# A gated cross-attention layer with mixture-of-experts: search steps from a table, the first expert's late second chunk, the last wait on another queue, and bf16 operands for seven counting rounds

## The chip, the core and the metric

One core of a Trainium2 chip. The metric is device time in microseconds (us) of one launch. TensorE is PE in the profile (its weight loads PEld), VectorE is DVE, ScalarE is ACT, GpSimd is POOL and SyncE is SP. A "q" behind an engine's name (POOLq) is its sequencer: waits, branches, drains, DMA issues.

## The reference

```python
x = x + tanh(g_xattn[0]) * xattn(layernorm(x), ctx, ctx, Wq, bq, ..., bo)   # x [32,112,256], ctx [32,375,128], 16 heads
x = x + tanh(g_ffn[0]) * ffn(layernorm(x), Wg, W1, b1, W2, b2)

def ffn(x, Wg, W1, b1, W2, b2):          # 3584 tokens of 256, 8 experts, FF 1024
    S = sigmoid(xt @ Wg).T               # [8, 3584]
    G, I = top_k(S, 896)                 # each expert picks its 896 tokens
    hid = gelu(einsum('ekh,ehf->ekf', xt[I], W1) + b1[:, None, :])
    out = (einsum('ekf,efh->ekh', hid, W2) + b2[:, None, :]) * G[..., None]
    return zeros_like(xt).at[I.reshape(-1)].add(out.reshape(-1, h))
```

## The kernel before

The program runs in three stages, each a block whose five engine queues are written out by hand; a barrier of all engines stands between two blocks, and order and waits are semaphores in the code. No scheduler moves anything.

**Attention** fills the first 532 us and writes the residual to `out`, the normalised tokens to the HBM tensor `xn`, and the gate logits `lg` to SBUF. The change does not touch it.

**Routing** (`routing`, L1012) finds the 896th largest score of each expert. The scores, scaled and transposed, lie in `ST` (128 partitions x 224, f32). A round tries three thresholds per expert: `counts` (L1177) runs three DVE `tensor_scalar` with an accumulator output (L1179), one per threshold; one small PE matmul (L1133) sums the counts over the partitions of an expert into `pC`; DVE then picks the threshold that still has 896 tokens. Four coarse rounds (`best`, L1183) multiply by powers of two, eleven fine rounds (the loop at L1210) narrow the mantissa by two bits each. Between the counts of a fine round and the answer of PE, DVE does three small operations: `raised` (L1208) adds the step of the round before to the lower bound, L1217 divides the step by four, L1218 adds the new steps to the bound. L1221 and L1223 read the sums and set the next thresholds. Then the chosen rows are turned into index lists (`list_hot`, `list_rows`, `list_products`, `list_end`). POOL sets up constants meanwhile (15 `factors`, L1075, copied to PSUM by ACT, L1112) and splits the first expert's weights.

**Experts** (`experts`, L1267) runs eight experts in steps; step -1 only prepares expert 0. POOL gathers 7 x 128 token rows with indirect DMAs (L1349) into `ex`; the first four make chunk 0 (512 tokens, semaphore `gathered[0]`), the last three chunk 1 (384, `gathered[1]`). PE transposes them (`transposes`, L1546), ACT rounds them to `exh` (`tokens_high`, L1392), DVE keeps the rest in `exl` (`tokens_low`, L1455). The first layer takes six matmuls per 128 hidden columns (L1513; eight times f for each chunk), ACT applies Gelu twice (L1380, L1381), DVE makes `hl` (L1430); the second layer is L1527 and L1529. Results go through DVE and ACT to indirect scatter-adds on POOL (L1357), which count up `added`. In the first expert's step PE also does `list_products` for expert 1 behind f = 10, from rows that DVE makes between its `hl` operations. In step -1 PE transposes both chunks before the first L1513, and ACT and DVE round both. The program ends with POOL waiting for all of `added`, and the barrier of the block.

Of the kernel before, what the change touches and what calls it, by code (L numbers as in the profile page):

```python
# [1011 lines left out]
def routing(nc, T, W1, W2):  # L1012
# [3 lines left out]
    with ExitStack() as ctx:  # L1016
# [5 lines left out]
        def banks(name, n=2):  # L1022
# [5 lines left out]
        ST = sb("ST", [128, 2 * LQ])  # L1028
        junk = sb("junk", [128, 3, 2 * LQ], BF16)

        tries = sb("tries", [128, 3])
        held = [sb(f"held{i}", [128, 4]) for i in range(2)]
        power = sb("power", [128, 1])
        passing, low = [sb(f"passing{i}", [128, 1]) for i in range(2)], [sb(f"low{i}", [128, 1]) for i in range(2)]
        hits = sb("hits", [128, 3], BF16)
        factors = sb("factors", [128, 5, 3])
# [7 lines left out]
        gaps, base = [pF[:, 16 + 4 * i:19 + 4 * i] for i in range(3)], sb("base", [128, 3])  # L1044
# [8 lines left out]
                   [1.5, 2.0, 3.0], [0.125, 0.25, 0.375]]  # L1053
        ROUNDS = 4 + 11
# [10 lines left out]
        @block.gpsimd  # L1065
        def _(pool):
            def then(ins):
                ins.then_inc(consts, 1)
                then.n += 1
                pool.wait_ge(consts, then.n)  # L1070
            then.n = 0

            for k, row_of in enumerate(FACTORS):
                for j, f in enumerate(row_of):
                    pool.memset(factors[:, k, j:j + 1], f).then_inc(factors_set, 1)  # L1075
            then(pool.iota(T.iota_b[:], pattern=[[1, B]], base=0, channel_multiplier=0, allow_small_or_imprecise_dtypes=True))
# [24 lines left out]
            pool.wait_ge(parts_set, 4)  # L1101
            pool.tensor_copy(T.parts_e[:], T.parts[:, 0]).then_inc(T.listing, 1)
            for k in range(4):
                weights_low(pool, T, 0, at, k)

        @block.scalar
        def _(act):
# [3 lines left out]
            act.wait_ge(factors_set, 15)  # L1111
            act.activation(pF[:, 0:15], factors[:].rearrange("p a b -> p (a b)"), ACT.Copy).then_inc(factors_in, 1)  # L1112
# [39 lines left out]
        def _(dve):  # L1152
# [21 lines left out]
            dve.wait_ge(factors_in, 1)  # L1174
            link(dve.tensor_scalar(tries[:], pF[:, 0:3], held[0][:, 3:4], None, ALU.mult))

            def counts():  # L1177
                for j in range(3):
                    ins = dve.tensor_scalar(junk[:, j], ST[:], tries[:, j:j + 1], None, ALU.is_ge, ALU.add,  # L1179
# [3 lines left out]
            def best(k, at, r):  # L1183

                dve.wait_ge(summed, k + 1)
                dve.scalar_tensor_tensor(held[r][:, 0:3], pC[:, 0:3], float(CAP), tries[:], ALU.is_ge, ALU.mult)\
# [5 lines left out]
            for k in range(4):  # L1192
                counts()
# [3 lines left out]
                if k < 3:  # L1197
                    link(dve.tensor_scalar(tries[:], pF[:, 3 * k + 3:3 * k + 6], now, None, ALU.mult))

            link(dve.tensor_scalar(power[:].bitcast(I32), now.bitcast(I32), 0x7F800000, None, ALU.bitwise_and))  # L1200
            link(dve.tensor_scalar(gaps[0], pF[:, 12:15], power[:], None, ALU.mult))
            link(dve.tensor_scalar(tries[:], gaps[0], now, None, ALU.add))

            def step_of(r):
                return gaps[r % 3][:, 0:1]

            def raised(r, old):
                return dve.scalar_tensor_tensor(low[r % 2][:], step_of(r), passing[r % 2][:], old, ALU.mult, ALU.add)  # L1208

            for r in range(ROUNDS - 4):  # L1210
                counts()
                if r > 0:
                    n[0] += 1
                    raised(r - 1, now).then_inc(v, 1)
                    now = low[(r - 1) % 2][:]
# [3 lines left out]
                dve.wait_ge(v, n[0])  # L1219
                dve.wait_ge(summed, r + 5)  # L1220
                link(dve.tensor_scalar(hits[:], pC[:, 0:3], float(CAP), None, ALU.is_ge, ALU.add, accum_out=passing[r % 2][:]))  # L1221
                if r < ROUNDS - 5:
                    link(dve.scalar_tensor_tensor(tries[:], step_of(r).to_broadcast([128, 3]), passing[r % 2][:], base[:], ALU.mult,  # L1223
                                                  ALU.add))
            link(raised(ROUNDS - 5, now))
            cand = low[(ROUNDS - 5) % 2][:]
            dve.tensor_scalar(gt[:], ST[:], cand, None, ALU.is_gt, ALU.add, accum_out=cnt[:, 0:1])
            dve.tensor_scalar(eq[:], ST[:], cand, None, ALU.is_equal, ALU.add, accum_out=ceq[:]).then_inc(counted, 1)
# [32 lines left out]
def experts(nc, T, xn, W1, b1, W2, b2, out):  # L1261

    CHUNK = [(0, 4), (4, NG)]
    with ExitStack() as ctx:
# [51 lines left out]
        def _(sp):  # L1316
# [16 lines left out]
            run(sp, step)  # L1333

        @block.gpsimd
        def _(pool):
# [24 lines left out]
            pool.wait_ge(added, NE * NG * 16)  # L1361

        @block.scalar
        def _(act):
# [4 lines left out]
            def step(i, r, live):  # L1369
                if live(0):  # L1370
# [3 lines left out]
                    for c, (g0, g1) in enumerate(CHUNK):  # L1374
                        n = (g1 - g0) * 128
                        for f in range(8):
# [5 lines left out]
                               .then_inc(hh_done, 1)  # L1382

# [3 lines left out]

                def tokens_high(c):
                    g0, g1 = CHUNK[c]
                    for kk in range(2):  # L1390
                        act.wait_ge(xt_ready, count(i, r, 1, 4, 2 * c + kk + 1))
                        act.activation(exh[:, kk, g0 * 128:g1 * 128], pT[kk][:, 0:(g1 - g0) * 128], ACT.Copy)\  # L1392
                           .then_inc(xh_done, 1)
# [11 lines left out]
                if live(1):  # L1405
# [8 lines left out]
        def _(dve):  # L1414
            def step(i, r, live):
# [7 lines left out]

                if live(0):
                    for c, (g0, g1) in enumerate(CHUNK):
                        n = (g1 - g0) * 128
                        for f in range(8):
# [3 lines left out]
                                              ALU.subtract).then_inc(hl_done, 1)  # L1431
                            if first:
# [17 lines left out]

                def tokens_low(c):
                    g0, g1 = CHUNK[c]
                    for kk in range(2):
                        dve.wait_ge(xh_done, count(i, r, 1, 4, 2 * c + kk + 1))
                        dve.tensor_tensor(exl[:, kk, g0 * 128:g1 * 128], pT[kk][:, 0:(g1 - g0) * 128],  # L1455
                                          exh[:, kk, g0 * 128:g1 * 128].bitcast(F32), ALU.subtract).then_inc(xl_done, 1)
# [21 lines left out]
                if live(1):  # L1478
# [15 lines left out]
        def _(pe):  # L1494
# [4 lines left out]
            def step(i, r, live):  # L1499
                first = isinstance(i, int) and i == 0 and r == 0  # L1500
                if live(0):
                    wh, wl = T.w1h[r % 2], T.w1l[r % 2]
                    pe.wait_ge(T.w_low, count(i, r, 0, 4, 4))
                    for c, (g0, g1) in enumerate(CHUNK):
                        n, cols = (g1 - g0) * 128, slice(g0 * 128, g1 * 128)
                        pe.wait_ge(xl_done, count(i, r, 0, 4, 2 * c + 2))
                        for f in range(8):
# [7 lines left out]
                            last.then_inc(h_ready, 1)  # L1515
                            if first and 8 * c + f == 10:
# [25 lines left out]
                def transposes(c):  # L1542
                    for kk in range(2):
                        wait(pe, xl_done, count(i, r, 1, 4, 2 * c + kk - 1))
                        for g in range(*CHUNK[c]):
                            last = pe.transpose(pT[kk][:, (g - CHUNK[c][0]) * 128:(g - CHUNK[c][0] + 1) * 128],  # L1546
                                                ex[:, g, kk * 128:(kk + 1) * 128], T.ident[:])
                        last.then_inc(xt_ready, 1)
# [6 lines left out]
                if live(1):  # L1555
# [52 lines left out]
```

## Time and profile before

| | us |
|---|---|
| three runs, median (lowest to highest) | 944.6 (944.58 to 944.62) |
| the profiled execution, time | 945.57 |
| its span in the profile | 943.8 |
| PE busy | 846.2 (90% of the span) |
| DVE busy | 694.2 (74%) |
| ACT busy | 611.8 (65%) |
| POOL busy | 235.8 (25%) |

The span runs from the first instruction to the last; 1.77 us of the profiled execution's time lie around it. Start times count from the start of the span. PE's clock in the rows ("PEclk") is the share of 2.4 GHz that was granted: 1.00 is 2.4 GHz, 0.50 is 1.2 GHz. In a timeline row the first number is the start, the second how long the row's instructions lasted; the bracket says how long the engine sat idle before it and who released it.

### The profile page before, as it was taken

Reading aid. Unit: us, or ns where it says so; the run is one execution under the profiler, and the core shown is the slowest. Engines: PE = TensorE matmul, PEld = TensorE weight load, DVE = VectorE, ACT = ScalarE, POOL = GpSimd, SP = SyncE. Lnnn points to the kernel's source line nnn. Section 1 sums busy time; section 2 is a strip of 40 time slices with the busy share of each in tenths; the row PEclk is TensorE's granted clock in tenths of the full one; section 3 lists DMA queues with packets and bytes.
Section 4 is the critical chain, followed back from the end, with each engine's and each line's share of the span. In section 5 each row is a group of like instructions: output and inputs, shape, how many; then the busy total and the mean of one; then the engine's idle time right before and its main releaser. Section 6 shows DMA issues by size and latency. Waiting matters only on the chain. (4 is left out here: it accounts for less than half of the span.)

```text
span 943.8 us, 22373 instructions
## 1 busy us (share of the span) xinstructions
PE 846.2 (90%) x8427; PEld 673.0 (71%) x8427; DVE 694.2 (74%) x1946; ACT 611.8 (65%) x1311; POOL 235.8 (25%) x202
## 2 busy tenths in 40 slices
PE   5898999999999999999998301899999999999994
PEld 3555777777777777777776100788888989888884
DVE  6786888888888888888885586678676767664541
ACT  2766787787787788788766111657494856757471
POOL 5650000000000000000000231166564756654403
PEclk9999999999999999999999555799999999999998
DMA  7836566566576566566511300334536152543203
GB/s 189 192 73 135 129 156 155 137 157 154 127 164 154 132 159 157 135 153 159 125 49 32 109 0 24 117 75 116 131 65 136 44 128 56 136 112 83 34 9 37
DMA packets 96211, 104.64 MB, mean 111 GB/s; under 512 B 11744, under 2 KB 92272, under 8 KB 96112
## 3 DMA queue, kind: packets, MB, share of 16 engines
q1 hardware_dynamic: 84128, 88.50, 37.1%
q0 software_dynamic: 10752, 14.69, 9.1%
q8 instruction: 64, 1.05, 0.5%
q10 hardware_dynamic: 1232, 0.12, 0.1%
q14 instruction: 35, 0.29, 0.1%
HBM read 39.60 MB, written 14.68 MB: 58 GB/s over the span
## 5 line engine op out<-in xcount | busy, mean ns | idle before, releaser
L430 DVE TENSOR_REDUCE a_nm<-a_pS 112x1 f32<-112x375 f32 x512 | 268.4, 543 | 53.6 <-PE a_pS L656 50.9
L286 ACT ACTIVATE a_P<-a_pT 128x448 f32<-128x448 f32 x258 | 135.6, 546 | 43.4 <-PE a_pT L650 43.0
L656 PE MATMUL a_pS<-a_kst,a_qst 96*112 96x375 bf16 x512 | 158.4, 330 | 3.2 <-DVE a_nm L430 2.9
L1527 PE MATMUL e_p<-w2hl,e_hh 128*128 128x512 f32 x448 | 159.7, 397 | 0.0
L650 PEld LDWEIGHTS a_pT<-a_qst,a_kst 98*128 98x128 bf16 x1536 | 105.9, 98 | 57.4 <-issue 13.4
L650 PE MATMUL a_pT<-a_qst,a_kst 98*128 98x112 bf16 x1536 | 139.1, 213 | 3.2 <-issue 1.6
L1529 PE MATMUL e_p<-w2hl,e_hl 128*128 128x256 f32 x448 | 125.1, 279 | 0.0
L294 ACT ACTIVATE a_kp<-a_pK,a_bk 128x375 bf16<-128x375 f32 x180 | 103.1, 573 | 28.4 <-PE a_pK L688 28.0
L1075 POOL MEMSET r_factors<- 128x1 f32 x15 | 0.6, 101 | 469.6 <-POOLq L62 469.4
L1357 POOL DMA_INDIRECT out_dram<-e_y,e_idx x56 | 89.4, 1596 | 110.0 <-ACT e_y L1386 102.2
L1430 DVE TENSOR_TENSOR e_hl<-e_hid,e_hh 128x384 fp32r<-128x384 f32 (+1 forms) x128 | 77.9, 623 | 51.0 <-ACT e_hh L1381 45.2
L1527 PEld LDWEIGHTS e_p<-w2hl,e_hh 128*128 128x128 f32 x448 | 84.0, 187 | 18.9
L1513 PE MATMUL e_p<-e_exh,w1h 128*128 128x512 f32 (+1 forms) x256 | 94.9, 371 | 1.3 <-ACT e_hh L1381 1.3
L1513 PE MATMUL e_p<-e_exl,w1h 128*128 128x512 f32 (+1 forms) x256 | 94.4, 369 | 0.0
L1513 PE MATMUL e_p<-e_exh,w1l 128*128 128x512 f32 (+1 forms) x256 | 94.3, 368 | 0.0
L1386 ACT ACTIVATE e_y<-e_y,e_gate 128x256 f32<-128x256 f32 x56 | 28.6, 511 | 96.3 <-DVE e_y L1449 94.9
L1380 ACT ACTIVATE e_hid<-e_p,e_b1e 128x384 f32<-128x384 f32 (+1 forms) x128 | 81.7, 638 | 10.6 <-PE e_p L1513 3.0
L1349 POOL DMA_INDIRECT e_ex<-xn_scratch,e_idx x56 | 80.0, 1428 | 20.0 <-issue 15.6
L1529 PEld LDWEIGHTS e_p<-w2hl,e_hl 128*128 128x128 f32 x448 | 84.1, 188 | 0.0
L1381 ACT ACTIVATE e_hh<-e_p,e_b1e 128x384 fp32r<-128x384 f32 (+1 forms) x128 | 80.9, 632 | 0.0
L286 ACT ACTIVATE a_room<-a_pT 128x448 f32<-128x448 f32 x126 | 66.4, 545 | 19.8 <-PE a_pT L650 19.5
L656 PEld LDWEIGHTS a_pS<-a_kst,a_qst 96*112 96x112 bf16 x512 | 61.6, 129 | 15.0 <-DVE a_nm L430 7.9
(217 smaller groups left out, 1528.6 us busy)
## 6 DMA issues: line engine op xcount, KB each, us to landing
a_kst<-a_kp SPq DMA_DIRECT2D x192, 192.0 KB, 3.6
w<-in_L_ffn_W_dram SPq DMA_DIRECT2D x16, 1024.0 KB
a_qst<-a_qp SPq DMA_DIRECT2D x96, 112.0 KB, 3.5
a_craw<-in_ctx_dram SPq DMA_DIRECT2D x32, 128.0 KB
a_room<-in_x_dram SPq DMA_DIRECT2D x8, 448.0 KB, 5.9
a_xb<-in_x_dram SPq DMA_DIRECT2D x32, 112.0 KB, 2.9
out_dram<-a_x SPq DMA_DIRECT2D x32, 112.0 KB, 1.9
xn_scratch<-a_x SPq DMA_DIRECT2D x32, 112.0 KB, 2.1
```

Of the source, the lines that this page charges most:

```text
L286: act.activation(P[(4 * b + quad) % 3][:, c, :], pT[u % 2][:, 0:4 * LQ], ACT.Exp).then_inc(exp_done, 1)
L294: act.activation(kp[b % 2][:, part, t, 0:LK], k_bank(b, t)[:, 0:LK], ACT.Identity, bias=bk[:, t:t + 1])\
L430: dve.tensor_reduce(nm[:, h:h + 1], pS[h % 2][0:LQ, 0:LK], AXX, ALU.max, negate=True).then_inc(s_used, 1)
L650: last = pe.matmul(pT[u % 2][:, j * LQ:(j + 1) * LQ], kst[b % 4][:, h, c * 128:(c + 1) * 128], q_of(b, slice(None), h), start=True, stop=True)
L656: pe.matmul(pS[h % 2][0:LQ, 0:LK], q_of(b, slice(0, ROWS), h), kst[b % 4][0:ROWS, h, 0:LK], start=True, stop=True).then_inc(s_ready, 1)
L1349: pool.indirect_dma_start(out=ex[:, g, :], out_offset=None, in_=xn, in_offset=bass.IndirectOffsetOnAxis(ap=idx[p][:, g:g + 1], axis=0))\
L1357: pool.indirect_dma_start(out=out, out_offset=bass.IndirectOffsetOnAxis(ap=idx[r % 2][:, g:g + 1], axis=0), in_=y[g][:], in_offset=None, c ...
L1380: act.activation(hid[k % 4][:, 0:n], p1[k % 3][:, 0:n], ACT.Gelu, bias=b1e[:, f:f + 1])
L1381: act.activation(hh[:, f, g0 * 128:g1 * 128], p1[k % 3][:, 0:n], ACT.Gelu, bias=b1e[:, f:f + 1])\
L1513: last = pe.matmul(p1[(8 * c + f) % 3][:, 0:n], w[:, k, fs], v[:, k, cols], start=(j == 0), stop=(j == 5))
L1527: pe.matmul(p2[g % 2][:], hh[:, f, rows], T.w2hl[r % 2][:, f].rearrange("p q d -> p (q d)"), start=(f == 0), stop=(f == 7), skip_group_che ...
L1529: last = pe.matmul(p2[g % 2][:, 0:D], hl[:, f, rows], T.w2h[r % 2][:, f, :], start=False, stop=(f == 7), skip_group_check=True)
```

## The change

Four edits, two in `routing` and two in `experts`:

1. **Steps from a table.** POOL writes a table of the steps of all eleven fine rounds (`spans`: 0, 1, 2, 3 times 2^-3, 2^-5, ...), ACT copies it to PSUM, and DVE multiplies it once by the power of two (128x44). The lower bound is column 0 of `held_tries`, the thresholds columns 1 to 3, so one operation sets both. `raised` and the division are gone.
2. **bf16 counts.** `STu` holds the upper 16 bits of each word of `ST` as bf16. The four coarse rounds and the first three fine ones count on it (7 rounds, 21 counts); their thresholds have few enough mantissa bits that the comparison is the same.
3. **The late second chunk and filler matmuls.** Expert 0's chunk 1 is transposed behind f = 1 of the first layer, and rounded by ACT and DVE there, not in step -1. Around the transposes of chunk 0 PE runs 15 and 6 matmuls (`keep_clock`) on the first expert's weights into a bank that nothing reads.
4. **The last wait** for `added` stands on SP, not on POOL.

```diff
@@ routing
+        STu = sb("STu", [128, 2 * LQ], BF16)
+        held_tries = sb("tries", [128, 4])
+        tries = held_tries[:, 1:4]
...
+            for r in range(FINE):
+                pool.memset(units[:, r], 2.0 ** (-3 - 2 * r)).then_inc(factors_set, 1)
+            pool.iota(spans[:], pattern=[[0, FINE], [1, 4]], ...).then_inc(factors_set, 1)
+            pool.wait_ge(factors_set, 13 + FINE)
+            pool.tensor_tensor(spans[:], spans[:], units[:], ALU.mult).then_inc(factors_set, 1)
...
-            act.wait_ge(factors_set, 15)
-            act.activation(pF[:, 0:15], factors[:].rearrange("p a b -> p (a b)"), ACT.Copy).then_inc(factors_in, 1)
+            act.wait_ge(factors_set, 14 + FINE)
+            act.activation(pF[:, 0:12], factors[:].rearrange("p a b -> p (a b)"), ACT.Copy).then_inc(factors_in, 1)
+            act.activation(spans_in, spans[:].rearrange("p r j -> p (r j)"), ACT.Copy).then_inc(factors_in, 1)
...
             link(dve.tensor_copy(ST[:], pT[:, 0:2 * LQ]))
+            link(dve.tensor_copy(STu[:], ST[:].bitcast(BF16).rearrange("p (c w) -> p c w", w=2)[:, :, 1]))
...
-                counts()
+                counts(STu)
...
+            link(dve.tensor_scalar(steps, spans_in.rearrange("p (r j) -> p r j", j=4), power[:], None, ALU.mult))
+            link(dve.tensor_scalar(held_tries[:], steps[:, 0], now, None, ALU.add))
...
-                if r > 0:
-                    raised(r - 1, now).then_inc(v, 1)
-                if r < ROUNDS - 5:
-                    link(dve.tensor_scalar(gaps[(r + 1) % 3], gaps[r % 3], 0.25, None, ALU.mult))
-                    link(dve.tensor_scalar(base[:], gaps[(r + 1) % 3], now, None, ALU.add))
+                counts(STu if r < 3 else ST)
+                if not final:
+                    link(dve.tensor_scalar(base[:], steps[:, r + 1], held_tries[:, 0:1], None, ALU.add))
...
@@ experts
             run(sp, step)
+            sp.wait_ge(added, NE * NG * 16)
...
             run(pool, step)
-            pool.wait_ge(added, NE * NG * 16)
...
+                def keep_clock(n):
+                    for _ in range(n):
+                        pe.matmul(p1[2][:], T.w1h[0][:, 0, 0:128], T.w1h[0][:, 0, 0:512], start=True, stop=True)
...
                             last.then_inc(h_ready, 1)
+                            if first and 8 * c + f == 1:
+                                pe.wait_ge(gathered[1], 16 * 3)
+                                transposes(1, 0)
...
+                if not live(0):
+                    pe.wait_ge(T.w_high, 4)
+                    keep_clock(15)
                 if live(1):
                     pe.wait_ge(gathered[0], count(i, r, 1, 16 * 4, 16 * 4))
                     transposes(0)
+                if not live(0):
+                    keep_clock(6)
```

In the same way `tokens_high(1, 0)` stands in ACT's loop and `tokens_low(1, 0)` in DVE's, each behind the second f of expert 0.

Place one, DVE in a fine round (r_junk is the counts' output, r_pC the sums of PE; r_v is DVE's own semaphore). Before:

```order
L1179 TENSOR_SCALAR r_junk,r_cnt<-r_ST,r_tries 128x224 [waits r_v]
L1179 TENSOR_SCALAR r_junk,r_cnt<-r_ST,r_tries 128x224 x2
L1208 SCALAR_TENSOR_TENSOR r_low<-r_pF,r_passing,r_low 128x1
L1217 TENSOR_SCALAR r_pF<-r_pF 128x3
L1218 TENSOR_SCALAR r_base<-r_pF,r_low 128x3 [waits r_v]
L1221 TENSOR_SCALAR r_hits,r_passing<-r_pC 128x3 [waits r_summed,r_v]
L1223 SCALAR_TENSOR_TENSOR r_tries<-r_pF,r_passing,r_base 128x3 [waits r_v]
```

And now:

```order
L1191 TENSOR_SCALAR r_junk,r_cnt<-r_STu,r_tries 128x224 [waits r_v]
L1191 TENSOR_SCALAR r_junk,r_cnt<-r_STu,r_tries 128x224 x2
L1220 TENSOR_SCALAR r_base<-r_pF,r_tries 128x4
L1222 TENSOR_SCALAR r_hits,r_passing<-r_pC 128x3 [waits r_summed,r_v]
L1226 SCALAR_TENSOR_TENSOR r_tries<-r_pF,r_passing,r_base 128x4 [waits r_v]
```

One operation is left between the counts and the read of the sums, where there were three; the three counts read r_STu in the first three fine rounds, r_ST in the rest.

Place two, PE at the start of the experts (e_pT takes the transposes, e_p the matmuls' results). Before:

```order
L1496 MATMUL e_pT<-ident,e_b1raw 128x64
L1546 MATMUL e_pT<-ident,e_ex 128x128 x14
L1513 MATMUL e_p<-e_exh,w1h 128x512
L1513 MATMUL e_p<-e_exl,w1h 128x512
L1513 MATMUL e_p<-e_exh,w1l 128x512
```

And now, down to the second transposes:

```order
L1503 MATMUL e_pT<-ident,e_b1raw 128x64
L1519 MATMUL e_p<-w1h 128x512 x15
L1513 MATMUL e_pT<-ident,e_ex 128x128 x8
L1519 MATMUL e_p<-w1h 128x512 x6
L1533 MATMUL e_p<-e_exh,w1h 128x512
...
L1533 MATMUL e_p<-e_exh,w1l 128x512
L1513 MATMUL e_pT<-ident,e_ex 128x128 x6
L1533 MATMUL e_p<-e_exh,w1h 128x512
```

Fifteen fillers stand ahead of chunk 0's eight transposes, six behind them, and chunk 1's six transposes stand behind twelve matmuls of the first layer.

Place three, the last rows of POOL and SP. Before, POOL:

```order
L1357 DMA out_dram<-e_y,e_idx 3584x256 [waits e_y_done,e_added]
L1357 DMA out_dram<-e_y,e_idx 3584x256 [waits e_y_done] x6
L1264 UNCONDITIONAL_BRANCH [waits e_added]
```

And now, POOL and then SP:

```order
L1359 DMA out_dram<-e_y,e_idx 3584x256 [waits e_y_done,e_added]
L1359 DMA out_dram<-e_y,e_idx 3584x256 [waits e_y_done] x6
L1265 UNCONDITIONAL_BRANCH
```

```order
L1331 DMA e_b2s<-in_L_ffn_b_dram 128x256 [waits e_y_read]
L1265 UNCONDITIONAL_BRANCH [waits e_added]
```

The wait for the scatter-adds has moved from POOL's last branch to SP's.

## Rows read from the trace of the kernel before

**Rows 1.** Windows: stretch, busy us of five engines, PE's clock, DMA share, GB/s.
```profile
537.00:572.00 35.00, 2.99 (x17) 1.69 (x17) 30.65 (x175) 3.90 (x4) 10.98 (x8) 0.50 0.08 27
584.00:598.00 14.00, 5.07 (x19) 4.22 (x20) 4.29 (x12) 2.49 (x6) 7.10 (x9) 0.50 0.38 104
600.00:601.00 1.00, 1.00 (x5) 0.83 (x4) 0.00 (x0) 0.99 (x2) 0.00 (x0) 0.92 1.08 386
```

**Rows 2.** Timeline of DVE, one middle fine round: start, duration, line, operation.
```profile
551.00 0.45 DVE L1179 TENSOR_SCALAR_CACHE_REDUCE r_junk<-r_ST,r_tries 128x224 bf16<-128x224 f32 x1
...
552.11 0.21 DVE L1208 SCALAR_TENSOR_TENSOR r_low<-r_pF,r_passing,r_low 128x1 f32<-128x1 f32 x1
...
552.43 0.22 DVE L1218 TENSOR_SCALAR r_base<-r_pF,r_low 128x3 f32<-128x3 f32 x1
552.76 0.16 DVE L1221 TENSOR_SCALAR_CACHE_REDUCE r_hits<-r_pC 128x3 bf16<-128x3 f32 x1
...
553.22 0.45 DVE L1179 TENSOR_SCALAR_CACHE_REDUCE r_junk<-r_ST,r_tries 128x224 bf16<-128x224 f32 x1
```

**Rows 3.** Timeline of DVE, the last fine round, behind its counts.
```profile
569.87 0.21 DVE L1208 SCALAR_TENSOR_TENSOR r_low<-r_pF,r_passing,r_low 128x1 f32<-128x1 f32 x1
570.33 0.16 DVE L1221 TENSOR_SCALAR_CACHE_REDUCE r_hits<-r_pC 128x3 bf16<-128x3 f32 x1 [0.24 <-PE r_pC L1133]
```

**Rows 4.** Timeline of DVE, ahead of the rounds.
```profile
533.52 0.29 DVE L1164 TENSOR_SCALAR r_en<-r_en 112x256 f32<-112x256 f32 x1 [0.55 <-ACT r_en L1109]
...
536.90 0.39 DVE L1171 COPY r_ST<-r_pT 128x224 f32<-128x224 f32 x1 [0.80 <-PE r_pT L1127]
...
537.45 0.22 DVE L1175 TENSOR_SCALAR r_tries<-r_pF,r_held 128x3 f32<-128x3 f32 x1
```

**Rows 5.** Timeline of POOL, the last five of fifteen constants.
```profile
533.04 0.23 POOL L1075 MEMSET r_factors<- 128x1 f32 x5 [0.23 <-issue]
```

**Rows 6.** Timeline of PE, from the end of routing to the first expert.
```profile
587.04 0.36 PE L1496 MATMUL e_pT<-ident,e_b1raw 64*128 64x64 f32 x1 [4.56 <-DMA e_b1raw<-in_L_ffn_b_dram]
591.62 1.94 PE L1546 MATMUL e_pT<-ident,e_ex 128*128 128x128 f32 x8 [4.21 <-DMA e_ex<-xn_scratch,e_idx]
595.24 1.54 PE L1546 MATMUL e_pT<-ident,e_ex 128*128 128x128 f32 x6 [1.68 <-DMA e_ex<-xn_scratch,e_idx]
596.43 0.78 PE L1513 MATMUL e_p<-e_exh,w1h 128*128 128x512 f32 x1
```

**Rows 7.** Timeline of PE, the first expert later in its first layer.
```profile
600.30 0.39 PE L1513 MATMUL e_p<-e_exh,w1h 128*128 128x512 f32 x1
600.54 0.40 PE L1513 MATMUL e_p<-e_exl,w1h 128*128 128x512 f32 x1
...
609.44 0.34 PE L1513 MATMUL e_p<-e_exh,w1h 128*128 128x384 f32 x1
```

**Rows 8.** Timeline of ACT and of DVE at the same place.
```profile
587.44 0.22 ACT L1366 ACTIVATE e_b1s<-e_pT 128x64 f32<-128x64 f32 x1 [6.96 <-PE e_pT L1496]
...
593.44 1.48 DVE L1455 TENSOR_TENSOR e_exl<-e_pT,e_exh 128x512 fp32r<-128x512 f32 x2 [9.86 <-ACT e_exh L1392]
```

**Rows 9.** The chain that ended last: start, length, engine, tile, line, count.
```profile
612.73 0.82 PE e_pR L970 x32
...
840.46 0.87 PE e_pT L1546 x8
```

**Rows 10.** Timeline of POOL, the last scatter-add.
```profile
933.60 1.56 POOL L1357 DMA_INDIRECT out_dram<-e_y,e_idx x1 [1.24 <-ACT e_y L1386]
```

**Rows 11.** One line's instructions, the end of the experts' block: min/median/max ns, first and last start.
```profile
L1264 POOLq COMPARE_BRANCH  x1: 41/41/41, 937.3 to 937.3; - x1
L1264 POOLq DRAIN  x1: 6075/6075/6075, 937.5 to 937.5; - x1
```

**Rows 12.** The same view for the end of the routing block.
```profile
L1016 POOLq DRAIN  x1: 6527/6527/6527, 545.1 to 545.1; - x1
```

**Rows 13.** Timeline of POOL, its last work in routing.
```profile
546.91 4.63 POOL L1002 TENSOR_TENSOR w2hl<-w,w2hl 128x1024 fp32r<-128x1024 f32 x2
```

More of the change, by code:

```diff
@@ L1028, in routing @@
         ST = sb("ST", [128, 2 * LQ])
+        STu = sb("STu", [128, 2 * LQ], BF16)
         junk = sb("junk", [128, 3, 2 * LQ], BF16)
[L1031 removed]
+        held_tries = sb("tries", [128, 4])
+        tries = held_tries[:, 1:4]
         held = [sb(f"held{i}", [128, 4]) for i in range(2)]
         power = sb("power", [128, 1])
[L1034 removed]
+        passing, cand = sb("passing", [128, 1]), sb("cand", [128, 1])
         hits = sb("hits", [128, 3], BF16)
[L1036 removed]
+        FINE = 11
+        factors, spans = sb("factors", [128, 4, 3]), sb("spans", [128, FINE, 4])
+        units = sb("units", [128, FINE, 4])
         cnt, ceq, row = sb("cnt", [128, 3], BF16), sb("ceq", [128, 1], BF16), sb("row", [128, 1], BF16)
@@ L1043, in routing @@
         pF = banks("pF", 1)[0]
-        gaps, base = [pF[:, 16 + 4 * i:19 + 4 * i] for i in range(3)], sb("base", [128, 3])
+        spans_in, steps = pF[:, 16:16 + 4 * FINE], pF[:, 64:64 + 4 * FINE].rearrange("p (r j) -> p r j", j=4)
+        base = sb("base", [128, 4])
         pT, pC, pP, pR = banks("pT", 1)[0], banks("pC", 1)[0], banks("pP", 1)[0], banks("pR", 1)[0]
@@ L1197, in _ @@
                 if k < 3:
-                    link(dve.tensor_scalar(tries[:], pF[:, 3 * k + 3:3 * k + 6], now, None, ALU.mult))
+                    link(dve.tensor_scalar(tries, pF[:, 3 * k + 3:3 * k + 6], now, None, ALU.mult))
             link(dve.tensor_scalar(power[:].bitcast(I32), now.bitcast(I32), 0x7F800000, None, ALU.bitwise_and))
-            link(dve.tensor_scalar(gaps[0], pF[:, 12:15], power[:], None, ALU.mult))
-            link(dve.tensor_scalar(tries[:], gaps[0], now, None, ALU.add))
@@ new lines, in _ @@
+            link(dve.tensor_scalar(held_tries[:], steps[:, 0], now, None, ALU.add))
+            for r in range(FINE):
+                final = r == FINE - 1
+                counts(STu if r < 3 else ST)
+                if not final:
+                    link(dve.tensor_scalar(base[:], steps[:, r + 1], held_tries[:, 0:1], None, ALU.add))
+                dve.wait_ge(summed, r + 5)
+                link(dve.tensor_scalar(hits[:], pC[:, 0:3], float(CAP), None, ALU.is_ge, ALU.add, accum_out=passing[:]))
+                if final:
+                    link(dve.scalar_tensor_tensor(cand[:], steps[:, r, 1:2], passing[:], held_tries[:, 0:1], ALU.mult, ALU.add))
+                else:
+                    link(dve.scalar_tensor_tensor(held_tries[:], steps[:, r, 1:2].to_broadcast([128, 4]), passing[:], base[:], ALU.mult,
@@ L1224, in _ @@
                                                   ALU.add))
[L1225 to L1228, printed above, removed]
+            dve.tensor_scalar(gt[:], ST[:], cand[:], None, ALU.is_gt, ALU.add, accum_out=cnt[:, 0:1])
+            dve.tensor_scalar(eq[:], ST[:], cand[:], None, ALU.is_equal, ALU.add, accum_out=ceq[:]).then_inc(counted, 1)
@@ L1369, in step, with tokens_high @@
             def step(i, r, live):
+                first = isinstance(i, int) and i == 0 and r == 0
+                def tokens_high(c, off=1):
+                    g0, g1 = CHUNK[c]
+                    for kk in range(2):
+                        act.wait_ge(xt_ready, count(i, r, off, 4, 2 * c + kk + 1))
+                        act.activation(exh[:, kk, g0 * 128:g1 * 128], pT[kk][:, 0:(g1 - g0) * 128], ACT.Copy)\
+                           .then_inc(xh_done, 1)
                 if live(0):
@@ L1382, in step @@
                                .then_inc(hh_done, 1)
+                            if first and k == 1:
+                                tokens_high(1, 0)
                 def scaled(g):
@@ L1404, in step @@
                     scaled(4)
-                if live(1):
+                if live(0) and live(1):
                     tokens_high(1)
@@ L1422, in at, with tokens_low @@
                     return count(i, r, 2, per, 0)
+                def tokens_low(c, off=1):
+                    g0, g1 = CHUNK[c]
+                    for kk in range(2):
+                        dve.wait_ge(xh_done, count(i, r, off, 4, 2 * c + kk + 1))
+                        dve.tensor_tensor(exl[:, kk, g0 * 128:g1 * 128], pT[kk][:, 0:(g1 - g0) * 128],
+                                          exh[:, kk, g0 * 128:g1 * 128].bitcast(F32), ALU.subtract).then_inc(xl_done, 1)
                 if live(0):
@@ L1431, in step @@
                                               ALU.subtract).then_inc(hl_done, 1)
+                            if first and k == 1:
+                                tokens_low(1, 0)
                             if first:
@@ L1477, in step @@
                     list_rows(dve, T, new, 1)
-                if live(1):
+                if live(0) and live(1):
                     tokens_low(1)
@@ L1500, in step, with transposes @@
                 first = isinstance(i, int) and i == 0 and r == 0
+                def transposes(c, off=1):
+                    for kk in range(2):
+                        wait(pe, xl_done, count(i, r, off, 4, 2 * c + kk - 1))
+                        for g in range(*CHUNK[c]):
+                            last = pe.transpose(pT[kk][:, (g - CHUNK[c][0]) * 128:(g - CHUNK[c][0] + 1) * 128],
+                                                ex[:, g, kk * 128:(kk + 1) * 128], T.ident[:])
+                        last.then_inc(xt_ready, 1)
+                def keep_clock(n):
+                    for _ in range(n):
+                        pe.matmul(p1[2][:], T.w1h[0][:, 0, 0:128], T.w1h[0][:, 0, 0:512], start=True, stop=True)
                 if live(0):
@@ L1540, in step @@
                     second(2, 4)
[L1542 to L1548, printed above, removed]
+                if not live(0):
+                    pe.wait_ge(T.w_high, 4)
+                    keep_clock(15)
                 if live(1):
```

41 lines of the change are left out of this document (9 added, 32 removed).

## The prediction

> **What bounds the kernel now.** I read the page's busy shares first, then its slices, then the windows around the two slices where PE is nearly idle. Attention keeps PE busy and is untouched; the experts' steps after the first keep PE busy too, so the change can only act in routing, in the first microseconds of the experts, and at the end. In the search, DVE is busy 30.65 of 35 us and PE 2.99 [rows 1]: the stage is one chain of small DVE operations with a short PE sum in each round. In the first 14 us of the experts no engine is half busy [rows 1]: the chain there is gather, transposes, rounding, first matmuls, all at PE's lower level, 0.50 of 2.4 GHz; the clock rises only within 600 to 601 us [rows 1]. At the end the last scatter-add is issued at 933.60 and leaves its row at 935.16 [rows 10], POOL's wait passes at 937.3, and then a drain of POOL lasts 6.075 us, to 943.5, the last thing before the closing barrier [rows 11]. The span ends at 943.8.
>
> **Steps from a table.** A middle round takes 553.22 - 551.00 = 2.22 us [rows 2]. From the first small operation behind the counts to the read of the sums it is 552.76 - 552.11 = 0.65 us with three operations there [rows 2], and 570.33 - 569.87 = 0.46 in the last round, which has one [rows 3]; there the read waits for PE. The changed round has one, so it should cost what the last one does: 0.19 less. Nine rounds have three operations today, the first fine one has two (I take 0.1 for it), the last one: 9 x 0.19 + 0.1 = **-1.8 us**. The most it could be is the time of both removed operations, 552.43 - 552.11 = 0.32, in nine rounds, 2.9; the least is nothing, if the 4-wide operation is as slow as the three.
>
> The step table costs one multiply that is 41 columns wider, on PSUM. The PSUM copy of 224 columns lasts 0.39 and the 3-column PSUM operation 0.22 [rows 4], so 41 more columns are about **+0.05**. POOL gets eleven more fills, an iota and a multiply. Its last five fills took 0.23 [rows 5], 0.05 each; eleven and two wider ones are about 1.1 us, so the factors are set near 534.4 instead of 533.3. DVE wants them at 537.45 [rows 4]: **nothing**, with some 2.5 us of cover for ACT's two short copies. Without that cover it would cost 1.1.
>
> **bf16 counts.** The copy that makes `STu` is new on the chain. A 256-column SBUF operation lasts 0.29, the PSUM copy of 224 lasts 0.39 [rows 4]; the copy reads every second half word, so I take the upper one: **+0.4**, between 0.3 and 0.5. What the 21 counts gain has no row, since none reads bf16. The bounds: a count lasts 0.45 for 224 columns [rows 2], the same form 0.16 for 3 columns [rows 2], so 0.29 is streaming. Halved it saves 0.145 x 21 = 3.0 us, quartered 0.22 x 21 = 4.6; the other bound is nothing. I take **nothing**, by the nearest row: a plain f32 operation from SBUF does 256 columns in 0.29 [rows 4], this form needs 0.45 for 224 of the same type. It does not use the faster rate that the plain form has in f32, so I don't expect that bf16 gives it one. The Trainium skill, SBUF — State Buffer, Who interferes with whom, says that `tensor_scalar` can enter the two-port modes, but not the form that also writes out its accumulator. For f32 the trace agrees by that pair of rows; for bf16 no run here shows it yet.
>
> **Start of the experts.** I keep the clock time of the trace before; all of it lies earlier by what routing gains. The fillers follow ACT's copy of b1, 587.44 + 0.22 = 587.7 [rows 8]. At the lower level 512 columns take (600.30 - 596.43) / 9 = 0.43, at the upper one 600.54 - 600.30 = 0.235 [rows 6, 7]. The clock rose some 3.7 us after the first 512-column matmul at 596.43 [rows 1, 6]; the fillers are the same shape, so it should rise near 591.4, after nine of them. The other six take 1.4: they end at 592.9. Chunk 0's eight transposes now start there, not at 591.62 [rows 6], but last 0.87 at the upper level [rows 9], not 1.94: they end at 593.8 (before 593.56). The rounding ended 593.44 + 1.48 - 593.56 = 1.4 us behind them [rows 6, 8], so at 595.2; the six fillers in between need 1.4 as well. I allow 0.3 for issue: first real matmul at 595.5, before 596.43. Up to the first 384-column matmul it took 609.44 - 596.43 = 13.0 us [rows 6, 7]; now 48 x 0.235 = 11.3, plus six transposes at 0.11, 0.66: 11.9. Together 0.9 + 1.1 = 2.0 us. Behind f = 10 PE waits for the last row list of expert 1 (its products start at 612.73 [rows 9]); the list follows DVE's work for f = 7, which moves along. I take **-1.9**, between -2.3 and the +3.7 of a rival below.
>
> Who waits for what is moved: ACT's two copies and DVE's two subtractions now stand between f = 1 and f = 2, with Gelu and the row lists queued behind them. In the trace PE is the slowest of the three in this loop, at 1.41 us for an f (six matmuls); ACT and DVE each get about 1 us more once, which their slack in the next four f works off. The second gather lands at 595.24 [rows 6], the new wait for it comes at 595.5 + 2.8 = 598.3, so it is covered by 3 us. The fillers write a bank that the first real use starts afresh: no wait.
>
> **The last wait.** POOL's drain may begin when the last scatter-add is issued, about 935.2 + 0.2, not at 937.5. If it still takes 6.075 us it ends at 941.5, and SP's wait has passed at 937.3: **-2.1**. If it ends at 943.5 whatever its start, nothing. I see no reason for a loss, since POOL does nothing that it didn't do. I take -2.1: POOL has no work of its own left at 937.5, so the time looks like the drain's own.
>
> **Sum.** -1.8 + 0.05 + 0.4 + 0 - 1.9 - 2.1 = -5.35. The profiled execution took 945.57, span 943.8 and 1.77 around it; it would become 940.2. The median of the runs lies 0.97 below it, so I forecast **939.3 us**. A measurement of this kernel can tell about 0.2% (1.9 us) from no change.
>
> **Rivals.**
>
> - *The drain waits for something else* (30%). At the end of routing POOL's drain starts at 545.1 and lasts 6.527, to 551.6 [rows 12], and POOL's own last work ends at 546.91 + 4.63 = 551.5 [rows 13]: there a drain is a wait for what still runs. If the last one waits for leftovers of the indirect DMAs that end at 943.5 anyway, the fourth edit does nothing: 939.3 + 2.1 = 941.4. Against it: nothing in the rows runs after 937.3.
> - *The counts are faster in bf16* (11%): 3.0 to 4.6 us more, 934.7 to 936.3. The Trainium skill, VectorE: DVE Perf Modes, The perf-mode tier table, gives `tensor_scalar` four times the rate on bf16 in SBUF and twice on f32; by that rule the counts would take the larger gain. Against it stands that the counting form shows no double rate on f32 today [rows 2, 4].
> - *The fillers stand in the way* (8%): the clock does not rise during them, and rises only behind the first real matmuls, as it does now. Then 15 x 0.43 + 1.94 + 6 x 0.43 = 11.0 us pass from 587.7 to the first real matmul, 598.7, 2.2 later than before, and the late transposes cost 1.5 at the lower level inside the loop: +3.7 in place of -1.9, so 939.3 + 5.6 = 944.9, slower than before. It decides at 598.7: a rise before that gives most of my term, one behind it this. For it: the 14 transposes before, over 5 us, raised nothing [rows 1, 6]. Against it: the first matmuls of this very shape did in 3.7 us.
> - Anything else, such as a stall that the moved work brings to ACT or DVE in the first expert (1 to 3 us, 940 to 942.5): 6%.
>
> The forecast as it stands keeps 45%.
>
> **How the numbers follow.** My own case spans 938.6 to 940.1, the drain's rival 940.7 to 942.2. Together they hold three quarters; the range runs from 936.0, which takes in the halved counts, to 942.4. Faster by over 0.2% (below 942.7): 45 + 30 + 11 and part of the rest, less some doubt on all steps at once: 0.86. Within 0.2%: 0.10, mostly the fillers' rival. Slower by over 0.2%: 0.04.
>
> **What would show it.** Middle rounds of 2.03 us from count to count; counts on `STu` 0.45 long like those on `ST`; fillers that start 0.43 apart and end 0.235 apart, and a first real matmul 0.3 us behind the rounding's end; POOL's drain starting 0.2 us behind its last scatter-add's row and again about 6.1 us long. Wrong would be: rounds still 2.2, counts below 0.35, fillers all 0.43 apart, PE idle before f = 5 to 7 or before the list products by more than 0.3, or a drain that is 8 us long.

## The result and the profile after

The changed kernel takes **940.85 us** (median of 8 runs, 938.83 to 942.55); the kernel before took 944.3 in the same session (8 runs). The ratio is 0.9965, 95% interval [0.9953, 0.9977]: faster, and by more than the 0.2% that a measurement of this kernel can tell from no change. The forecast was 939.3. Run again beside the kernel before in another session, the changed kernel had 939.8 and a ratio of 0.9934 [0.9921, 0.9947].

The profiled execution took 941.04, with a span of 939.3. To see where 943.8 - 939.3 = 4.5 us went, I cut both spans at the same instructions and subtract the starts of their rows. The same cuts serve for every experiment, and each column is untouched by most edits, so its scatter shows. All numbers are in us, each kernel from one profiled execution. S1 runs from the copy to `ST` to the first count; S2 from there to the comparison behind the search (the one with `cand`); S3 from the first row list (`idx`, L984, at 584.47 after, 582.75 before) to the first transpose of `e_ex`; S4 from there to the first 384-column matmul; S5 to the last scatter-add's start; S6 to the end of the span.

| kernel | S1 | S2 | S3 | S4 | S5 | S6 |
|---|---|---|---|---|---|---|
| before | 0.81 | 33.08 | 8.87 | 17.82 | 324.16 | 10.20 |
| changed | 1.60 | 31.18 | 8.93 | 14.73 | 322.53 | 8.64 |
| changed_again | 1.60 | 31.19 | 9.55 | 14.73 | 322.67 | 8.69 |
| no_bf16_copy | 0.81 | 31.20 | 9.09 | 14.72 | 322.55 | 8.61 |
| wait_on_pool | 1.61 | 31.19 | 9.00 | 14.74 | 322.51 | 10.34 |
| no_fillers | 1.60 | 31.19 | 8.89 | 18.05 | 322.51 | 8.57 |
| old_with_sp_wait | 0.81 | 33.08 | 8.87 | 18.01 | 322.51 | 8.60 |
| old_with_table | 0.81 | 31.18 | 8.85 | 17.45 | 322.52 | 10.18 |
| fillers_early_chunk | 1.60 | 31.18 | 9.66 | 14.98 | 322.54 | 8.63 |
| no_copy_early_chunk | 0.81 | 31.19 | 10.07 | 14.55 | 322.55 | 8.74 |
| no_copy_15_fillers | 0.81 | 31.18 | 9.22 | 14.72 | 322.53 | 8.60 |

The changed parts (S1 to S4 and S6) gain 5.7 us in the first profile and 5.0 in the second; the forecast had 5.35. Two more things moved in the first pair. S5 is 1.63 shorter, because of a stall in the old profile: PE idles 1.27 us for ACT in the seventh expert, from 866.86 on. The two other profiles with the old start of the experts, one of them with the old tail as well, have 322.5 there, so the stall was that execution's. And the copy to `ST` itself starts at 539.72, not 536.90 [rows 4], 2.82 later, behind an attention that nobody changed. One PE row of the changed kernel's timeline in attention, and a window behind it (columns as in [rows 1]):

```profile
76.73 0.53 PE L650 MATMUL a_pT<-a_qst,a_kst 98*128 98x112 bf16 x4 [1.58 <-issue]
```
```profile
77.00:83.00 6.00, 6.00 (x27) 4.25 (x26) 2.21 (x5) 2.98 (x7) 0.00 (x0) 0.50 0.72 146
```

PE stands idle for 1.58 us ahead of 76.73, and then its granted clock is 0.50, the 1.2 GHz level, for six microseconds. In the kernel before the same gap is followed by 1.00:

```profile
75.86 0.36 PE L650 MATMUL a_pT<-a_qst,a_kst 98*128 98x112 bf16 x4 [1.58 <-issue]
```
```profile
77.00:83.00 6.00, 5.69 (x48) 3.81 (x47) 4.42 (x10) 5.12 (x12) 0.00 (x0) 1.00 0.55 112
```

Of the 2.82 us, 76.73 - 75.86 = 0.87 lie ahead of the gap and 1.95 behind it, so the fall cost some 1.9 us and not all of the 2.82. The second profile of the changed kernel has the gap but no such fall. The eight timed runs fit it: the mean clock is 0.960 in the one of 938.83 and 0.956 in the one of 942.55.

A fall in these first microseconds behind the gap stands in six of the eleven profiles that have at least part of the new start of the experts, and in none of the three with the old start. The kernel before scatters as widely in its timed runs, 942.26 to 946.91 with mean clocks of 0.956 to 0.950 in one session. So falls are likely there too, but that the change leaves their number alone is not shown.

**Search.** One middle fine round (timeline of DVE, changed kernel):

```profile
554.40 0.45 DVE L1191 TENSOR_SCALAR_CACHE_REDUCE r_junk<-r_STu,r_tries 128x224 bf16<-128x224 bf16 x1
...
555.50 0.22 DVE L1220 TENSOR_SCALAR r_base<-r_pF,r_tries 128x4 f32<-128x4 f32 x1
555.96 0.16 DVE L1222 TENSOR_SCALAR_CACHE_REDUCE r_hits<-r_pC 128x3 bf16<-128x3 f32 x1 [0.24 <-PE r_pC L1144]
...
556.42 0.45 DVE L1191 TENSOR_SCALAR_CACHE_REDUCE r_junk<-r_ST,r_tries 128x224 bf16<-128x224 f32 x1
```

The round is 2.02 us (2.22 in [rows 2]); the read of the sums now waits for PE, where before it waited for nothing [rows 2]. Counts last 0.45 on bf16 and on f32 alike. The tile costs more than expected; DVE and POOL where it is made:

```profile
540.15 0.75 DVE L1183 COPY r_STu<-r_ST 128x224 bf16<-128x224 bf16 x1
```
```profile
540.10 0.67 POOL L1106 TENSOR_TENSOR r_S<-r_S,parts 112x256 f32<-112x256 f32 x1
541.31 0.67 POOL L1110 TENSOR_TENSOR parts<-r_S,parts 112x256 bf16<-112x256 f32 x1
```

POOL's first subtraction starts 0.05 ahead of the copy and ends at 540.77; the copy ends 0.13 behind it. The second one starts at 541.31, beside the first count.

**Start of the experts** (timeline of PE):

```profile
588.30 5.26 PE L1519 MATMUL e_p<-w1h 128*128 128x512 f32 x15 [0.31 <-ACT e_b1s L1367]
593.40 1.04 PE L1513 MATMUL e_pT<-ident,e_ex 128*128 128x128 f32 x8
594.19 1.63 PE L1519 MATMUL e_p<-w1h 128*128 128x512 f32 x6
596.17 0.47 PE L1533 MATMUL e_p<-e_exh,w1h 128*128 128x512 f32 x1 [0.35 <-DVE e_exl L1433]
```

Eight transposes take 1.04 in place of 1.94 [rows 6]; windows of the same place show the clock rise under the fillers:

```profile
590.00:591.00 1.00, 1.00 (x3) 0.75 (x3) 0.00 (x0) 0.00 (x0) 0.70 (x2) 0.50 0.25 62
591.00:592.00 1.00, 1.00 (x4) 0.80 (x3) 0.00 (x0) 0.00 (x0) 0.69 (x2) 0.68 0.32 102
592.00:594.00 2.00, 2.00 (x13) 1.67 (x12) 0.00 (x0) 0.00 (x0) 1.63 (x2) 1.00 0.45 131
```

**Tail.** POOL's last scatter-add (timeline), and the end of the block by its line (min/median/max ns, first and last start):

```profile
930.66 1.56 POOL L1359 DMA_INDIRECT out_dram<-e_y,e_idx  x1 [1.24 <-ACT e_y L1398]
```
```profile
L1265 POOLq DRAIN  x1: 8642/8642/8642, 930.4 to 930.4; - x1
L1265 SPq COMPARE_BRANCH  x1: 38/38/38, 934.5 to 934.5; - x1
```

The drain's row now opens at 930.4, ahead of the scatter-add, and closes at 939.04, 6.8 us behind the scatter-add's row; before it was 943.58 - 935.16 = 8.4 [rows 10, 11]. The row's length alone, 8.64, says nothing, since it opens while POOL still works. So the forecast's two signs on this row, a drain of about 6.1 us as right and one of 8 us as wrong, could not be read off it; the experiments below decide.

### The profile page after: what moved, and what is told of

Its sections match the earlier page's. It is cut to its first block and busy times, and to the rows that moved or that the text cites. A ratio compares the mean times of both kernels' runs of the same rounds, so it can differ in the third digit from the quotient of the medians.

```text
span 939.3 us, 22406 instructions
## 1 busy us (share of the span) xinstructions
PE 852.2 (91%) x8448; PEld 677.3 (72%) x8448; DVE 691.7 (74%) x1927; ACT 612.1 (65%) x1312; POOL 234.3 (25%) x212
## 3 DMA queue, kind: packets, MB, share of 16 engines
q8 instruction: 64, 1.05, 0.5%
```

## The experiments

**changed_again**: no edit.

> The changed kernel once more. Theory: its profile holds a gain of 7.3 us from the start of routing to the end, of which a fall of the PE clock in attention (76.3 to 83.1 us of the profile, behind 1.58 us in which PE stood idle) took 2.8 away; that fall has nothing to do with the change and comes in some executions only. Then without the fall attention ends near 532.4 and the time is near 938.2, with it near 535.3 and 941. Rival: the change moved attention's end for good (other addresses, other code); then attention ends at 535.3 again. Also measured again: the first list row index to the first 384-column matmul 23.7 us (before 26.7), the last scatter-add's row to the end of POOL's drain 6.85 us (before 8.4).

Measured: 939.8, the copy to `ST` at 537.71 and no fall of the clock behind the gap. The same program runs with the fall and without it, so the fall belongs to the execution. From the gap to the copy it is 461.1 us here and 463.0 with the fall: 1.9 us, not the 2.8 of the expectation.

**no_bf16_copy**

```
-            link(dve.tensor_copy(STu[:], ST[:]...[:, :, 1]))
-                counts(STu)
+                counts()
-                counts(STu if r < 3 else ST)
+                counts()
```

> The changed kernel without the bf16 tile: no copy of the upper halves, all counts on the f32 tile. Theory: the counts cost the same in both types (0.45 us each), so the only difference is the copy, 0.82 us on DVE's chain: 0.8 us less between the start of routing and the list's end (48.4 instead of 49.2 us), the total 0.8 us lower. Rival: the bf16 counts do save something per round that single durations do not show (pitch, PE's wait); then the coarse rounds and the first three fine ones become longer than 2.12 and 2.02 and the stage is not shorter.

Measured: S1 falls by 0.79, S2 stays. The copy is pure loss. Median 939.3, ratio 0.9934 [0.9918, 0.9950], the same ratio as changed_again: 0.8 us is within the scatter of the runs.

**wait_on_pool**

```
-            sp.wait_ge(added, NE * NG * 16)
+            pool.wait_ge(added, NE * NG * 16)
```

> The changed kernel with the last wait for the scatter-adds back on POOL. Theory A: the drain needs about 6.1 us of its own, counted from when POOL is free of the last scatter-add; in the changed kernel that is 0.8 us behind the scatter's row (its end 6.85 behind the row), with the wait on POOL it starts when the adds have landed, 2.3 us behind the row: end 8.4 us behind the row, time 1.5 us more. Theory B: the drain ends with something else of the DMAs that the wait does not move: 6.85 us again and no difference. As forecast: 2.1 us more.

Measured: S6 10.34 against 8.69. The drain starts behind the wait and is, to the nanosecond, as long as before:

```profile
L1265 POOLq DRAIN  x1: 6075/6075/6075, 936.0 to 936.0; - x1
```

A drain that waited for something of the DMAs would have ended when it did without the edit. This one moved with its start: theory A. Ratio 0.9957 [0.9943, 0.9971].

**no_fillers**

```
-                    pe.wait_ge(T.w_high, 4)
-                    keep_clock(15)
...
-                if not live(0):
-                    keep_clock(6)
```

> The changed kernel without the 15 and 6 filler matmuls (the second chunk still comes late). Theory: the clock then rises only some 3 us behind the first real matmul, and the first expert loses about what the fillers gained: from the first list index to the first real matmul 12.5 to 13 us instead of 11.7 (transposes at the lower level), and to the first 384-column matmul 25.5 to 26.5 instead of 23.7: 2 to 2.5 us more in all. Rival: the late second chunk alone brings the gain, the fillers nothing: within 0.5 us of 23.7.

Measured: S4 18.05, 0.23 longer than before, and the clock rises at 602 to 603, behind the first real matmuls. In this execution the late chunk alone gains nothing. But the clock rose some 5.8 us behind the first real matmul (596.91), where in the kernel before it took 3.7; what the late chunk is worth with the rise at the same place is not shown. Ratio 0.9951 [0.9937, 0.9964].

**old_with_sp_wait**: the same move of the wait as the change, in the kernel before, alone.

> The kernel before with only the last wait moved to SyncE. Theory A (the drain's own 6.08 us, counted from 0.8 us behind the last scatter-add's row): row to end of drain 6.85 us instead of 8.4, total 1.5 to 1.6 us less than before. Forecast's size: 2.1 less. It is also a second profile of the other old parts: if the stall of ACT in the seventh expert (1.27 us of idle PE at 866.8 in the profile before) belongs to the old program, it is here again and the way from the first 384-column matmul to the last scatter-add takes 324.2 us; if it was chance, 322.5 as in the changed kernel. In the same way the load of b1 lands 4.3 us behind the first index (old) or 3.2 (chance).

Measured: S6 8.60, ratio 0.9984 [0.9971, 0.9996], S5 322.51. The stall of ACT was that one execution's. The load of b1 was used 4.52 us behind the first row list, against 3.3 in old_with_table, so that too varies between executions of old code.

**old_with_table**: the routing of no_bf16_copy in the kernel before.

> The kernel before with only the steps from a table (counts on the f32 tile, old start of the experts, old wait). Theory: from the first count to the comparison behind the search 31.2 us instead of 33.1 (middle rounds 2.03 instead of 2.22), nothing else moves: total 1.9 us less than before. Rival: the shorter rounds are given back at the start of the experts, where the first gather or the load of b1 would be waited for longer: then index to first 384-column matmul grows over 26.7 and the total falls by under 1 us.

Measured: S2 31.18, S3 and S4 not longer, ratio 0.9977 [0.9960, 0.9995]. The whole 1.9 arrives in the stages; the ratio of the runs, 0.05% to 0.4% less time, is too wide to say more.

**fillers_early_chunk**

```
-                            if first and 8 * c + f == 1:
-                                pe.wait_ge(gathered[1], 16 * 3)
-                                transposes(1, 0)
...
-                if live(0) and live(1):
+                if live(1):
                     pe.wait_ge(gathered[1], count(i, r, 1, 16 * 3, 16 * 3))
                     transposes(1)
```

(ACT's and DVE's two operations go back with it.)

> The changed kernel with its 21 fillers, but the second chunk of the first expert is transposed and rounded ahead of the first matmul again, as before. Theory: the clock is up at the transposes, so the six transposes cost 0.8 us, but they wait for the second gather, and the first matmul for the first rounding; between index and first real matmul 12 to 13 us, first real to first 384-column matmul 48 x 0.235 = 11.3: together 23.5 to 24.5, about what the changed kernel has (23.7 to 24.3). So the fillers carry the gain and the late chunk nearly nothing. Rival: without the late chunk the first matmul waits for the second gather (as far behind the first as before, 3.6 us from transpose to transpose): 26 us.

Measured: S4 14.98 against 14.73; PE waits 0.45 for the second gather. So in S4 the fillers carry 2.8 us, and the late chunk 0.25 on top of them here. The 0.25 is not steady: in no_copy_early_chunk below, the fillers ended later, the second gather had landed, and S4 with the early chunk is 14.55, shorter than with the late one. A gain of the late chunk is not shown. Ratio 0.9951 [0.9933, 0.9969].

**pool_work_at_end**

```
             run(pool, step)
+            pool.memset(ex[:, 0:4, :], 0.0)
```

> The changed kernel with one more POOL instruction behind the last scatter-add: a fill of 1024 columns that nothing reads. Its row shows when POOL is free. Theory A: the drain counts from the end of POOL's own work, so the end of the drain moves out by the fill's length (1 us or more) and lies 6.1 us behind the fill's end. Theory B: the drain ends when leftovers of the indirect DMAs end, 6.85 us behind the last scatter-add's row; a fill shorter than that changes nothing.

Timeline of POOL and the drain:

```profile
929.23 1.56 POOL L1359 DMA_INDIRECT out_dram<-e_y,e_idx  x1 [1.24 <-ACT e_y L1399]
930.21 1.55 POOL L1363 MEMSET e_ex<- 128x1024 f32 x1
```
```profile
L1265 POOLq DRAIN  x1: 8837/8837/8837, 929.0 to 929.0; - x1
```

The fill overlaps the scatter-add's row, so the end moves by only 0.2 us (S6 8.87, against 8.57 to 8.74 in the others with the wait on SP), not by 1; but 929.0 + 8.84 = 937.84 is 6.1 behind the fill's end, 931.76. That fits theory A, a drain of 6.1 us from the end of POOL's own work, with a fill that mostly fitted into the 0.8 us behind the row. The shift of 0.2 is small; wait_on_pool is the stronger evidence.

**dve_forms**

```
+            link(dve.tensor_scalar(junk[:, 0], ST[:], tries[:, 0:1], None, ALU.is_ge))
+            link(dve.tensor_scalar(junk[:, 1], STu[:], tries[:, 0:1], None, ALU.is_ge))
+            link(dve.tensor_copy(junk[:, 2], STu[:]))
+            link(dve.tensor_copy(probe_f[:], ST[:]))
+            link(dve.tensor_copy(junk[:, 0], ST[:]))
+            link(dve.tensor_scalar(junk[:, 1], up, tries[:, 0:1], None, ALU.is_ge))
```

> The changed kernel with six more DVE operations ahead of the search that nothing reads, each on 128x224 and one behind the other: the comparison of a count but without its sum, on f32 (A) and on the bf16 tile (B), a copy bf16 to bf16 (C), f32 to f32 (D), f32 to bf16 (E), and the comparison on every second bf16 of the f32 tile (F). Theory: the summing form has one rate for both types, so the 0.45 us of a count is the form's; without the sum B is clearly below A (0.15 to 0.2 against 0.25 to 0.3), and F, like the copy that makes the tile (0.75), is slow because it reads with a stride of two elements. Rival: nothing on DVE gains by bf16 here; then B equals A and C equals D.

Measured: A 0.79, B 0.28, C 0.22, D 0.28, E 0.28, F 0.34. The slow one:

```profile
537.14 0.79 DVE L1190 TENSOR_SCALAR r_junk<-r_ST,r_tries 128x224 bf16<-128x224 f32 x1
```

Not as expected: F is quick, so the stride does not explain the copy's 0.75. A lies on POOL's second subtraction, which runs from 537.13 to 537.80, and ends 0.13 behind it. Hence the next run.

**pool_later**

```
-            pool.wait_ge(v, 4)
+            pool.wait_ge(v, 14)
```

(The six operations of dve_forms stay in; POOL's cast and subtractions wait until they are done.)

> The kernel of dve_forms, with POOL's splitting of S (a cast, a subtraction, a cast, a subtraction, until here at the same time as the copy of the upper halves and the first of the six operations) held back until DVE has done the six. Theory: the copy's 0.75 us and A's 0.79 us are waits for the end of POOL's two subtractions of 0.67 us, begun 0.05 and 0.01 us ahead of them; without POOL beside them the copy takes about what F took, 0.34, and A about what B took, 0.28. Rival: the copy takes 0.75 for its stride of two half words and A 0.79 as the first of its kind; then both stay.

Timeline of DVE, without POOL beside it:

```profile
537.99 0.28 DVE L1184 COPY r_STu<-r_ST 128x224 bf16<-128x224 bf16 x1
...
538.68 0.34 DVE L1190 TENSOR_SCALAR r_junk<-r_ST,r_tries 128x224 bf16<-128x224 f32 x1
539.05 0.28 DVE L1191 TENSOR_SCALAR r_junk<-r_STu,r_tries 128x224 bf16<-128x224 bf16 x1
```

The copy falls from 0.75 to 0.28 and A from 0.79 to 0.34 (0.34 and 0.28 were expected): both had been held up by POOL's work beside them. The Trainium skill, SBUF — State Buffer, Who interferes with whom, says that DVE in a two-port mode, which `copy` and `tensor_scalar` without an accumulator can enter, contends with GpSimd: whichever issues first holds the shared ports for its whole instruction, and the other stands still. The trace agrees: in the changed kernel POOL was ahead by 0.05 us, and the copy ended 0.13 behind it. That is less than its 0.28 alone, so part of its time was not held up.

**no_copy_early_chunk** (edits of no_bf16_copy and fillers_early_chunk) and **no_copy_15_fillers** (no_bf16_copy, without `keep_clock(6)`):

> The parts that gained, without those that did not: table steps, fillers and the wait on SyncE; no bf16 tile, the second chunk early. Theory: 0.8 us less than the kernel with the early chunk and the copy: 938.8 by the median of runs, the search's copy to first count 0.81 us, index to first 384-column matmul 24 to 24.7, tail 8.6. Rival: no better than the changed kernel (939.8 to 940.9).

> The changed kernel without the bf16 tile and without the six fillers behind the transposes. Theory: the clock has risen in the first fifteen and PE's short wait for the first rounding (2 us) does not take it back: index to first 384-column matmul 23.7 to 24.3 as with all 21. Rival: the clock falls in that wait; then the first 512-column matmuls start 0.43 us apart again and the way is 1.5 us or more longer.

Measured: 939.09, ratio 0.9940 [0.9921, 0.9958], and 938.82, ratio 0.9931 [0.9915, 0.9948]. In the second S4 is 14.72 as with all 21 fillers, although PE idles 1.73 us ahead of the first real matmul; the last six fillers bring nothing. It keeps every gain and lies 0.8 us below the changed kernel by S1; the medians of runs can't separate the two.

## Why the prediction came out as it did

- **Steps from a table**, -1.8 + 0.05: S2 measured -1.90, and alone in the old kernel it arrived whole. The last round, whose read waits for PE, was the right row to read.
- **bf16 counts**, nothing gained: right, 0.45 on either type. The comparison without a sum gains 0.06 (0.34 to 0.28), far from a quarter; the rival of faster counts is out. The Trainium skill, SBUF — State Buffer, Who interferes with whom, keeps the form that writes its accumulator out of the two-port modes; the trace agrees for bf16 too, also in that the counts beside POOL's second subtraction (541.31) keep their 0.45 and 0.44.
- **POOL's setup at nothing, the copy at +0.4**: this is the step that failed. Alone the copy takes 0.28; in place it took 0.75 and S1 grew by 0.79. I asked who waits for POOL's constants and found cover, which held, but not what POOL does next. In the kernel before, POOL's first subtraction ran beside the copy to `ST`, which reads PSUM and lasts 0.39 with POOL beside it [rows 4] and without (pool_later):

```profile
536.73 0.67 POOL L1096 TENSOR_TENSOR r_S<-r_S,parts 112x256 f32<-112x256 f32 x1
```

  It starts 0.17 ahead of that copy there, and 0.38 behind it in the changed kernel, right in front of the new copy. That POOL is what holds the copy up is shown by pool_later; that the 0.55 come from eleven more fills, an iota and a multiply is read from POOL's rows, and no run moves the constants alone.
- **Start of the experts**, -1.9: measured -3.0 and -2.4 (S3 + S4). The clock rose under the fillers as argued, and the way from the first real to the first 384-column matmul came out as summed (11.96, forecast 11.9). What was mis-sized is the fillers' end: I put their start 5.0 us behind the first row list, by the load of b1 in the old profile; it was 3.8. So they ended at 8.9 in place of 10.2, when the gather was there too (8.89 without fillers). S3 still varies with the moment of the rise: the fifteen last 5.26 in one profile and 5.87 in the other. The 3.7 us to the rise, which I took from one profile, is one value of a scatter: 3.3 and 4.7 us in these two, 3.2 to 5.6 over the ten profiles with fillers. S3 + S4 is 23.7 to 25.0 in these ten and 26.3 to 26.9 in the three with the old start, so the gain stands, but its size in one pair is partly luck. The rival of fillers in the way is out for S4, though in part right for S3. The forecast also called no engine half busy in these 14 us; POOL has 7.10 there [rows 1], just over half, but no term uses it.
- **Last wait**, -2.1: measured -1.5 to -1.6. The drain is POOL's own, 6.075 long, and does not end with leftovers of the DMAs: that rival fell with wait_on_pool, and pool_work_at_end fits. If it is as long without the wait ahead of it, it counts from 0.8 us behind the scatter-add's row (939.04 - 6.075 = 932.97, the row ends at 932.22), where I took 0.2. That start was mis-sized.
- **Sum**: -5.35 forecast, -5.7 and -5.0 measured in the changed parts. That the sum is so near is in part luck: the copy cost 0.4 more than forecast and the last wait brought 0.5 to 0.6 less, while the start of the experts brought 0.5 to 1.1 more. The first session's medians differ by 3.45, the second's by 6.3; in the second the changed kernel lies 1.05 lower and the kernel before 1.8 higher. Falls of the clock in attention, 1.9 us where one was read, are of that size; for the timed runs they are only inferred from the mean clocks.

Left open: why ACT and DVE were late at 865 in the old profile, what POOL does in the 0.8 us behind a scatter-add's row, and why the last drain lasts 6.075 when that of routing ends 0.09 behind POOL's work [rows 12, 13]. Fewer than fifteen fillers were not tried, and whether the late chunk is worth anything beside them stays open.

## What to carry to other kernels

Before adding an operation to one engine's chain, lay the other engine's timeline beside it and shift it by everything that you add there: work that no one waits for can still stand in the way. Price a narrower type in the form that is used, with its sum. And compare stage by stage between fixed instructions; here chance ahead of the changed code, 2.82 us in one pair of profiles, was as large as half of the gain.

## What was not expected of the hardware

POOL's last drain lasts 6.075 us behind its wait for the scatter-adds, the same to the nanosecond in the three profiles that wait there (before, old_with_table, wait_on_pool). A fill on POOL started 0.58 us before the row of the indirect DMA ahead of it had ended. The granted clock can fall to 0.50 behind a gap of 1.58 us in PE's work in one execution (1.9 us lost) and not in the next of the same program. And in the first expert the clock rose 3.2 to 5.6 us behind the first filler, in ten executions of nearly the same code there.
